# Adding the epsilon of fourteen norms on VectorE instead of GpSimd, with new instruction orders, in a macaron block (MoE feed-forward, Mamba, MoE feed-forward) on eight cores

## The edit

The `tensor_scalar` that adds epsilon to the variance moves from GpSimd to VectorE, right behind the aggregate, and waits there for the aggregate. GpSimd then has one instruction per norm, the power. The semaphore `moment` now counts 2 per norm and `rstd` 1. The orders of all five queues are laid anew; they hold the same steps, except that the product `drive 3 2` goes from GpSimd to VectorE and `drive 4 1` the other way (both 128 x 1024), and that of the first units `1 7, 2 6, 2 7` come back to VectorE while `1 3, 2 2, 2 4` go to GpSimd.

```diff
-            def rstd(mv, rs, moment, needed, done, call):
+            def rstd(rs, moment, needed, done):
                 pool.wait_ge(moment, needed)
-                g_.tensor_scalar(rs, mv, EPS_LN, None, ALU.add).then_inc(done, 1)
-                pool.wait_ge(done, 2 * call + 1)
                 g_.tensor_tensor(rs, rs, mhalf[:, 0:rs.shape[1]], ALU.pow).then_inc(done, 1)
...
-            def stats(src, st, mv, stat, moment, call):
+            def stats(src, st, mv, rs, stat, moment, call):
                 for j, x in enumerate(src):
                     last = v.bn_stats(st[:, j, :], x)
                 last.then_inc(stat, 1)
...
                     last = v.bn_aggr(mv[:, j, :], st[:, j, :])
                 last.then_inc(moment, 1)
+                dve.wait_ge(moment, 2 * call + 1)
+                v.tensor_scalar(rs, flat(mv[:, 0:len(src), 1:2]), EPS_LN, None, ALU.add).then_inc(moment, 1)
...
     "dve": (around the last scans)
-fold 2 14, drive 3 1, fold 2 15, drive 3 0, drive 4 1, join 2, drive 4 2, scan 0 2, scan 0 1, carry 2, scan 0 0,
-carry 1, carry 0, drive 4 0, seen 0 0, drive 3 3, seen 0 1, seen 0 2, scan 0 3, carry 3, seen 0 3, scan 1 0, y_gate
-0, seen 1 0, m_add 0, pre_norm 2, pre_apply 2, scan 1 1, scan 1 2, drive 4 3, seen 1 2, seen 1 1, scan 1 3,
-route_top 2, seen 1 3, route_rest 2, y_gate 1, m_add 1, gate 4 0, pre_norm 3, gate 4 1, gate 4 2, pre_apply 3, gate
-4 3, gate 4 4, route_top 3, route_rest 3, gate 4 5, gate 4 6, gate 4 7, out_norm 4, out_apply 4, gate 5 0, gate 5 1,
+low 3, fade 2, fold 2 10, fold 2 11, drive 2 6, dt_read 3, ratio 3, fold 2 12, join 1, softplus 3, drive 3 2, fold 2
+13, fold 2 14, z_silu, fold 2 15, drive 3 1, drive 3 0, join 2, drive 4 2, scan 0 0, drive 4 0, scan 0 2, scan 0 1,
+carry 2, carry 1, carry 0, drive 3 3, seen 0 0, seen 0 1, scan 0 3, seen 0 2, carry 3, scan 1 0, seen 0 3, scan 1 1,
+y_gate 0, seen 1 0, m_add 0, seen 1 1, pre_norm 2, pre_apply 2, scan 1 2, seen 1 2, route_top 2, drive 4 3, scan 1
+3, seen 1 3, route_rest 2, y_gate 1, m_add 1, gate 4 0, pre_norm 3, gate 4 1, pre_apply 3, gate 4 2, gate 4 3,
+route_top 3, route_rest 3, gate 4 4, gate 4 5, gate 4 6, gate 4 7, out_norm 4, gate 5 0, out_apply 4, gate 5 1, gate
...
     "pool":
-pre_norm 0, pre_norm 1, beta 0, beta 1, out_norm 0, m_norm 0, drive 0 1, out_norm 1, m_norm 1, drive 1 2, drive 1 7,
-out_norm 2, m_norm 2, drive 2 6, drive 2 7, out_norm 3, m_norm 3, drive 3 2, pre_norm 2, pre_norm 3, beta 2, beta 3,
+pre_norm 0, pre_norm 1, beta 0, beta 1, out_norm 0, m_norm 0, drive 0 1, out_norm 1, m_norm 1, drive 1 2, drive 1 3,
+out_norm 2, m_norm 2, drive 2 2, drive 2 4, out_norm 3, m_norm 3, drive 4 1, pre_norm 2, pre_norm 3, beta 2, beta 3,
```

More of the change, by code:

```diff
@@ L49 @@
     "pe": """
[L50 to L74, removed]
-    "act": """
@@ L76 @@
[L76 to L100, removed]
+turn_x 0, columns, logits 0, w1 0 0 0, w1 0 0 1, w1 0 0 2, w1 0 0 3, w1 0 1 0, w1 0 1 1, w1 0 1 2, w1 0 1 3, w1 0 2
@@ new lines @@
+0, w1 0 2 1, w1 0 2 2, w1 0 2 3, w1 0 3 0, w1 0 3 1, turn_cw 0, w1 0 3 2, w2 0 0, w1 0 3 3, base 0, w1 0 4 0, w2 0
+1, w2 0 2, turn_x 1, w2 0 3, turn_x 2, w1 0 4 1, w1 0 4 2, w1 0 4 3, w1 0 5 0, turn_x 3, w1 0 5 1, w1 0 5 2, w1 0 5
+3, w1 0 6 0, w2 0 4, w1 0 6 1, w1 0 6 2, logits 1, w1 0 6 3, w1 0 7 0, w1 0 7 1, w1 0 7 2, w1 0 7 3, w2 0 5, w2 0 6,
+w2 0 7, w1 1 0 0, w1 1 0 1, w1 1 0 2, turn_cw 1, w1 1 0 3, w1 2 0 0, w1 1 1 0, w1 1 1 1, base 1, w1 2 0 1, w1 1 1 2,
+w2 1 0, w1 1 1 3, m_turn 0, w1 1 2 0, w1 2 0 2, w1 1 2 1, in_x 0, w1 1 2 2, turn_cw 2, w1 1 2 3, w1 2 0 3, w1 1 3 0,
@@ new lines @@
+w1 1 3 1, base 2, x_proj 0, w1 1 3 2, w1 1 3 3, dt_proj 0, w2 1 1, w2 2 0, w2 1 2, w1 1 4 0, w1 1 4 1, w1 1 4 2, w1
+1 4 3, turn_cw 3, w1 1 5 0, w1 1 5 1, w1 1 5 2, w1 1 5 3, w1 1 6 0, w1 1 6 1, w2 1 3, w2 1 4, w1 1 6 2, w2 1 5, w1 2
+1 0, w1 1 6 3, w1 2 1 1, w1 1 7 0, w1 2 1 2, w1 1 7 1, w1 2 1 3, w1 1 7 2, w1 2 2 0, w1 1 7 3, w1 2 2 1, w1 2 2 2,
+w1 2 2 3, w2 1 6, w2 1 7, w2 2 1, w1 2 3 0, w1 2 3 1, w1 2 3 2, w2 2 2, w1 2 3 3, w1 2 4 0, w1 2 4 1, w1 2 4 2,
+m_turn 1, w1 2 4 3, w1 2 5 0, w1 3 0 0, in_x 1, base 3, w2 2 3, x_proj 1, dt_proj 1, w2 2 4, w1 2 5 1, w1 2 5 2, w1
@@ new lines @@
+3 0 1, w1 2 5 3, w1 2 6 0, w1 3 0 2, w1 2 6 1, w1 2 6 2, w1 3 0 3, w1 2 6 3, w1 2 7 0, w1 2 7 1, w1 2 7 2, w1 2 7 3,
+w2 2 5, w2 2 6, w2 2 7, w1 3 1 0, w2 3 0, w1 3 1 1, w1 3 1 2, w1 3 1 3, w1 3 2 0, w1 3 2 1, w1 3 2 2, w1 3 2 3, w1 3
+3 0, w1 3 3 1, w1 3 3 2, w1 3 3 3, w1 3 4 0, m_turn 2, w1 3 4 1, w1 3 4 2, w1 3 4 3, in_x 2, w2 3 1, x_proj 2, w2 3
+2, dt_proj 2, w2 3 3, w2 3 4, w1 3 5 0, w1 3 5 1, w1 3 5 2, w1 3 5 3, w1 3 6 0, w1 3 6 1, w1 3 6 2, w1 3 6 3, w1 3 7
+0, w1 3 7 1, w1 3 7 2, w1 3 7 3, w2 3 5, w2 3 6, w2 3 7, heat 0, heat 1, heat 2, m_turn 3, in_x 3, heat 3, heat 4,
@@ new lines @@
+x_proj 3, dt_proj 3, heat 5, heat 6, in_z, heat 7, heat 8, heat 9, ysum 0 0, heat 10, ysum 0 1, ysum 0 2, ysum 0 3,
+out_proj 0, ysum 1 0, turn_x 4, ysum 1 1, w1 4 0 0, w1 4 0 1, logits 2, w1 4 0 2, w1 4 0 3, ysum 1 2, w1 4 1 0, w1 4
+1 1, w1 4 1 2, w1 4 1 3, w1 4 2 0, w1 4 2 1, w1 4 2 2, w1 4 2 3, w1 4 3 0, w1 4 3 1, w1 4 3 2, w1 4 3 3, w1 4 4 0,
+w1 4 4 1, ysum 1 3, w2 4 0, turn_cw 4, w1 4 4 2, out_proj 1, base 4, w1 4 4 3, w2 4 1, w2 4 2, w1 4 5 0, w2 4 3,
+turn_x 5, w1 4 5 1, w1 4 5 2, w1 4 5 3, w1 4 6 0, w1 4 6 1, logits 3, w1 4 6 2, w1 4 6 3, w1 4 7 0, w1 4 7 1, w1 4 7
@@ new lines @@
+2, w2 4 4, w1 4 7 3, w2 4 5, w2 4 6, turn_cw 5, w1 5 0 0, w2 4 7, w1 5 0 1, w1 5 0 2, base 5, w1 5 0 3, w1 5 1 0, w1
+5 1 1, w1 5 1 2, w1 5 1 3, w2 5 0, w1 5 2 0, w1 5 2 1, w1 5 2 2, w1 5 2 3, w1 5 3 0, w2 5 1, w1 5 3 1, w1 5 3 2, w1
+5 3 3, w2 5 2, w1 5 4 0, w1 5 4 1, w1 5 4 2, w1 5 4 3, w1 5 5 0, w1 5 5 1, w2 5 3, w1 5 5 2, w1 5 5 3, w2 5 4, w1 5
+6 0, w1 5 6 1, w2 5 5, w1 5 6 2, w1 5 6 3, w1 5 7 0, w1 5 7 1, w1 5 7 2, w1 5 7 3, w2 5 6, w2 5 7""",
+    "act": """
+split 0, turn_x 0, split 1, split 2, split 3, route_top 0, w1 0 0 0, w1 0 0 1, w1 0 0 2, w1 0 0 3, w1 0 1 0, w1 0 1
@@ new lines @@
+1, w1 0 1 2, w1 0 1 3, w1 0 2 0, w1 0 2 1, w1 0 2 2, w1 0 2 3, split 4, turn_cw 0, w1 0 3 0, split 5, w1 0 3 1,
+split 6, w1 0 3 2, base 0, split 7, w1 0 3 3, w1 0 4 0, turn_x 1, turn_x 2, w1 0 4 1, w1 0 4 2, w1 0 4 3, w1 0 5 0,
+w1 0 5 1, turn_x 3, w1 0 5 2, w1 0 5 3, w1 0 6 0, w1 0 6 1, w1 0 6 2, w1 0 6 3, w1 0 7 0, w1 0 7 1, route_top 1, w1
+0 7 2, w1 0 7 3, w1 1 0 0, w1 1 0 1, w1 1 0 2, turn_cw 1, w1 1 0 3, w1 2 0 0, w1 1 1 0, w1 1 1 1, w1 2 0 1, w1 1 1
+2, base 1, a_setup, m_turn 0, w1 1 1 3, w1 1 2 0, w1 2 0 2, w1 1 2 1, silu 0, w1 1 2 2, w1 1 2 3, turn_cw 2, w1 2 0
@@ new lines @@
+3, w1 1 3 0, base 2, w1 1 3 1, w1 1 3 2, dt_read 0, sp_tanh 0, sp_exp 0, w1 1 3 3, squares 0, w1 1 4 0, w1 1 4 1, w1
+1 4 2, w1 1 4 3, w1 1 5 0, w1 1 5 1, turn_cw 3, w1 1 5 2, w1 1 5 3, w1 1 6 0, w1 1 6 1, fold 0 0, fold 0 1, fold 0
+2, fold 0 3, w1 1 6 2, w1 2 1 0, w1 1 6 3, w1 2 1 1, w1 1 7 0, w1 2 1 2, w1 1 7 1, w1 2 1 3, w1 1 7 2, w1 2 2 0, w1
+1 7 3, w1 2 2 1, w1 2 2 2, w1 2 2 3, fold 0 4, fold 0 5, fold 0 6, fold 0 7, fold 0 8, w1 2 3 0, w1 2 3 1, w1 2 3 2,
+w1 2 3 3, w1 2 4 0, w1 2 4 1, m_turn 1, w1 2 4 2, w1 2 4 3, w1 2 5 0, w1 3 0 0, fold 0 9, silu 1, fold 0 10, fold 0
@@ new lines @@
+11, fold 0 12, fold 0 13, fold 0 14, dt_read 1, sp_tanh 1, sp_exp 1, fold 0 15, squares 1, w1 2 5 1, w1 2 5 2, w1 3
+0 1, w1 2 5 3, w1 2 6 0, w1 3 0 2, w1 2 6 1, w1 2 6 2, w1 3 0 3, w1 2 6 3, w1 2 7 0, w1 2 7 1, w1 2 7 2, w1 2 7 3,
+fold 1 0, fold 1 1, fold 1 2, fold 1 3, base 3, fold 1 4, fold 1 5, w1 3 1 0, w1 3 1 1, w1 3 1 2, w1 3 1 3, w1 3 2
+0, w1 3 2 1, w1 3 2 2, w1 3 2 3, w1 3 3 0, w1 3 3 1, w1 3 3 2, w1 3 3 3, w1 3 4 0, m_turn 2, w1 3 4 1, w1 3 4 2, w1
+3 4 3, fold 1 6, fold 1 7, silu 2, fold 1 8, fold 1 9, fold 1 10, fold 1 11, fold 1 12, fold 1 13, dt_read 2, fold 1
@@ new lines @@
+14, sp_tanh 2, sp_exp 2, fold 1 15, squares 2, w1 3 5 0, w1 3 5 1, w1 3 5 2, w1 3 5 3, w1 3 6 0, w1 3 6 1, w1 3 6 2,
+w1 3 6 3, w1 3 7 0, w1 3 7 1, w1 3 7 2, w1 3 7 3, fold 2 0, fold 2 1, fold 2 2, fold 2 3, fold 2 4, m_turn 3, fold 2
+5, fold 2 6, fold 2 7, silu 3, fold 2 8, fold 2 9, fold 2 10, fold 2 11, fade 1, fade 2, dt_read 3, sp_tanh 3,
+sp_exp 3, fold 2 12, squares 3, z_silu, fold 2 13, fold 2 14, decay 0 2, fold 2 15, decay 0 0, scale_u, decay 0 1,
+decay 0 3, decay 1 0, decay 1 3, decay 1 1, decay 1 2, turn_x 4, w1 4 0 0, w1 4 0 1, w1 4 0 2, w1 4 0 3, w1 4 1 0,
@@ L101 @@
+w1 4 1 1, w1 4 1 2, w1 4 1 3, w1 4 2 0, w1 4 2 1, w1 4 2 2, w1 4 2 3, w1 4 3 0, w1 4 3 1, w1 4 3 2, route_top 2, w1
+4 3 3, w1 4 4 0, turn_cw 4, w1 4 4 1, base 4, w1 4 4 2, w1 4 4 3, w1 4 5 0, turn_x 5, w1 4 5 1, w1 4 5 2, w1 4 5 3,
+w1 4 6 0, w1 4 6 1, w1 4 6 2, w1 4 6 3, w1 4 7 0, w1 4 7 1, w1 4 7 2, route_top 3, w1 4 7 3, turn_cw 5, w1 5 0 0, w1
+5 0 1, w1 5 0 2, w1 5 0 3, w1 5 1 0, w1 5 1 1, w1 5 1 2, base 5, w1 5 1 3, w1 5 2 0, w1 5 2 1, w1 5 2 2, w1 5 2 3,
 w1 5 3 0, w1 5 3 1, w1 5 3 2, w1 5 3 3, w1 5 4 0, w1 5 4 1, w1 5 4 2, w1 5 4 3, w1 5 5 0, w1 5 5 1, w1 5 5 2, w1 5 5
@@ L103 @@
     "dve": """
```

(25 more changed lines are left out.)

30 lines of the change are left out of this document (16 added, 14 removed).

## The program it belongs to

```python
def _layernorm(x, axis=-1, eps=1e-05):
    m = jnp.mean(x, axis=axis, keepdims=True)
    v = jnp.var(x, axis=axis, keepdims=True)
    return (x - m) / jnp.sqrt(v + eps)

# _L0_ffn_ref: 8 experts, top 2, D = 128, DFF = 512
w = jax.nn.softmax(xf @ Wg + bg, axis=-1)
top_w, top_idx = jax.lax.top_k(w, K)
top_w = top_w / (top_w.sum(axis=-1, keepdims=True) + EPS_GATE)
cw = jnp.zeros((T, num_experts), xf.dtype).at[jnp.arange(T)[:, None], top_idx].add(top_w)
for e in range(num_experts):
    h = jax.nn.gelu(xf @ W1[e] + b1[e], approximate=False)
    out = out + cw[:, e:e + 1] * (h @ W2[e] + b2[e])
out = (out - out.mean(-1)) / jnp.sqrt(out.var(-1) + EPS_LN) * gamma + beta

# _L0_attn_ref: Mamba, D_INNER = 256, D_STATE = 16, 4 taps of convolution
h = exp(dt * A) * h + dt * B * u          # for each token
y = (sum over states of h * C + D_param * u) * silu(z)

x = x + 0.5 * _L0_ffn_ref(_layernorm(x), ...)
x = x + _L0_attn_ref(_layernorm(x), ...)
x = x + 0.5 * _L0_ffn_ref(_layernorm(x), ...)
```

## Baseline

| | |
|---|---|
| time, median of 3 runs | 262.31 us (261.21 to 264.43) |
| time of the profiled execution | 262.84 us |
| its span, slowest core (all cores 257.5 to 260.9) | 260.9 us |
| busy PE / DVE / ACT / POOL | 218.0 / 197.3 / 191.5 / 39.2 us |
| granted TensorE clock, slowest core (0.924), other cores | 0.932 to 0.952 |
| VectorE idle until TensorE has filled `work` for a gate | 16.3 us, 15 times |
| VectorE idle until the power of a norm: `f_rs`, `o_rs` | 2.5 us in 3 waits, 1.6 us in 2 waits |
| TensorE's heat matmuls idle until a scan on VectorE | 11.2 us, 3 times |
| TensorE idle until ScalarE's gelu | 7.6 us, 7 times |

### One profiled run, no edit

How to read it: one execution, slowest core, us unless ns; L and a number is a source line. 1 busy time by engine, 2 the same in 40 slices (tenths; PEclk the granted TensorE clock), 3 DMA queues, 4 the chain that set the end, 5 groups by cost and what they waited for, 6 DMA issues and landing times. The chain is left out here.

```text
span 260.9 us, 4679 instructions; the slowest of 8 cores (257.5 to 260.9 us)
## 1 busy us (share of the span) xinstructions
PE 218.0 (84%) x1497; PEld 191.9 (74%) x1497; DVE 197.3 (76%) x578; ACT 191.5 (73%) x454; POOL 39.2 (15%) x59
## 2 busy tenths in 40 slices
...
DMA packets 11796, 17.03 MB, mean 65 GB/s; under 512 B 1806, under 2 KB 7932, under 8 KB 11772
## 3 DMA queue, kind: packets, MB, share of 16 engines
...
...
## 5 line engine op out<-in xcount | busy, mean ns | idle before, releaser
L966 ACT ACTIVATE hid<-work,cols 128x256 f32<-128x256 f32 (+1 forms) x192 | 69.7, 447 | 18.9 <-PE work L1079 12.6
L1160 PE MATMUL work<-w,hid 128*128 128x128 f32 x640 | 78.1, 277 | 0.7 <-DVE acc L724 0.6
L1160 PEld LDWEIGHTS work<-w,hid 128*128 128x128 f32 x640 | 74.3, 192 | 2.9 <-DVE acc L724 1.2
L1077 PE MATMUL work<-x_hi,w_hi 128*128 128x256 f32 x128 | 42.6, 333 | 11.0 <-ACT hid L966 7.6
L1033 ACT ACTIVATE p_y<-after,a_neg 128x256 f32<-128x256 f32 x96 | 40.7, 465 | 13.3 <-DVE drive L854 12.9
L724 DVE SCALAR_TENSOR_TENSOR acc<-work,cw,acc 128x128 f32<-128x128 f32 x80 | 24.7, 344 | 17.9 <-PE work L1160 16.3
L1078 PE MATMUL work<-x_lo,w_hi 128*128 128x256 f32 x128 | 37.8, 295 | 0.0
L1079 PE MATMUL work<-x_hi,w_lo 128*128 128x256 f32 x128 | 37.7, 295 | 0.0
L854 DVE SCALAR_TENSOR_TENSOR drive<-p_y,drive 128x256 f32<-128x256 f32 x96 | 35.7, 416 | 2.1 <-ACT p_y L1033 2.0
L1077 PEld LDWEIGHTS work<-x_hi,w_hi 128*128 128x128 f32 x128 | 26.1, 204 | 14.7 <-ACT hid L966 8.1
L443 POOL TENSOR_TENSOR drive<-dtu,bc 128x512 f32<-128x512 f32 x10 | 17.7, 1798 | 65.9 <-DVE dtu L833 40.8
...
## 6 DMA issues: line engine op xcount, KB each, us to landing
...
```

Of the source, the lines that this page charges most:

```text
L966: s.activation(hid_part(f, e, m), bank(("w1", f, e, m))[:, 0:P * PASSES[f][1]], ACT.Gelu, bias=b1_col[:, e * M + m:e * M + m + 1]).then_in ...
L1077: t_.matmul(dst, hi_w, hi_x, start=first, stop=False)
L1160: last = t_.matmul(bank(step)[:, j * D:j * D + D], hid_part(f, e, m)[:, j * P:j * P + P], w2[:, e, m, :], start=m == 0, stop=m == M - 1)
```

## Forecast, written ahead of the run

No single engine bounds the kernel: VectorE from the middle to the last scan, TensorE in the last 30 us. Sum: 262.3 - 0.2 (last norm) - 1.3 (orders) + 0.5 = 261.3 us, range 258.0 to 265.0 in 8 of 10 cases.

## Timing with the edit

The kernel now needs 1.2% more time.

The changed kernel takes 265.65 us (median of 20 runs, 263.86 to 266.84) against 262.27 us before; the ratio is 1.0125 with a 95% interval of 1.0096 to 1.0155. It is slower, by about 3.3 us. (Medians here are of all runs, ratios leave disturbed runs out, so the two can differ by some tenths of a percent.) The profiled execution has a span of 264.1 us on its slowest core (core 4; the eight lie between 259.7 and 264.1, with granted clocks of 0.917 to 0.941; before they were 257.5 to 260.9 and 0.924 to 0.952).

A forecast was written before the change was run, and what follows sets the result against it.

The forecast's parts named there:

- The new orders gain 1.3 us: Last 36 us and 130 to 165 us: better weave returns a fifth of TensorE's idle time, 2 us, less about 0.7.
- TensorE has only expert work there that it can catch up while the routing is waited for: Pass 4: its norm comes one scan and one product later, but TensorE can catch up; no loss priced.
- The strongest way to the other side: VectorE's 2.8 us more lie wholly in its bound stretches, and pass 4's later norm leaves TensorE idle: 265 us.
- Around the last scans no order gets more out of VectorE: Before pass 4's routing: VectorE does the same work, with only 1.2 us idle in 20, so no gain.
- The earlier exponential takes its table loads off the gelus: Routing: its exponential comes earlier, so its table loads no longer fall on the gelus behind it; no size given.
- The last norm ends 0.2 us sooner: Very end, nothing hides the norm: 0.41 us for the GpSimd add becomes 0.19 us on VectorE, about 0.2 us gained.
- All other adds cancel to nothing, within half a microsecond: Other norms: 0.5 us gained where exposed, 0.5 to 1 us lost to fuller VectorE; nothing, within half a microsecond.

## Looking back

### Why the prediction was wrong

The forecast was 261.3 us, with a range of 258.0 to 265.0, and a likeliest case a little faster. The kernel takes 265.65 us, 1.25% (0.96 to 1.55%) more than before.

**The main cause is the new order of the second half of the kernel, and in it the places of the heat matmuls.** With the steps of all queues from the last Mamba unit on put back into the old order, and the epsilon on VectorE and the first half as changed, the loss was gone (ratio 1.0003, 0.9963 to 1.0043). With nothing but seventeen steps of TensorE's queue put back, the heats among them, it fell from 1.25% to 0.49% (0.11 to 0.86%); the same steps laid the new way into the kernel before cost 0.59% (0.20 to 0.97%). The rest of the second half's loss lies, by the traces, in a load that comes late and in TensorE's backlog at the end; no run changes either by itself.

Point by point:

- *The new orders gain 1.3 us: a better weave gives back a fifth of TensorE's idle time, less something for where it fails.* This is the step that failed. That the orders decide was right, the sign was wrong: the orders alone, with the epsilon left on GpSimd, cost 0.9% (0.47 to 1.32%), about 2.4 us. I had put the gain on idle time without reading one stage for what the new order does there. The first feed-forward was 0.7 and 1.7 us shorter in the two traces with its new order and the epsilon on GpSimd, but not in the three with the epsilon moved as well (161.9 to 162.4 us, 162.1 before); the second half took more than that back.
- *The heats were not in the sum at all.* They give no result, so I counted them as nothing. In the kernel before, four of them bridge the wait for the last unit's norm, and a fifth the wait for its split. With one less ahead of the turn and none behind it, TensorE stood idle for 2.51 and 1.02 us where it had been idle for 1.61 and 0.16 us, the granted clock fell ahead of the projection, and the stage's 30 matmuls took 8.00 us at a clock of 0.64, against 5.23 us at 1.00. The projection stands in the chain: `u_sb`, the step sizes, the scans all wait for it. On the mean of the cores the stage grew from 7.4 to 9.1 us, the largest single piece of the loss; with the old heat places in the changed kernel it was 7.1 us on all eight cores. The trace of before had it, in a stretch that none of the rows I went by covers: the clock was 1.00 in this stage on six of eight cores, and the new order took the heats away. The Trainium skill, "TensorE: Matmul & The Clock Gate", Part 1, says that TensorE's clock is set by how busy it has been of late. The traces here agree: with more idle time ahead of it the stage had low clock on six cores of eight in the old kernel with the new places, and on all eight in the changed one, for two before.
- *TensorE has only expert work there that it can catch up while the routing is waited for.* This failed, for 0.8 us. With the norm of pass 4 one scan and one product later, its normalised tokens come 32.5 us behind the step sizes instead of 30.3, while the routing weights come at 44.4 us instead of 44.7 (cores without the waits below). So TensorE has 11.9 us instead of 14.4 for expert work ahead of the weights: 85 matmuls were done in the stage ahead of them instead of 97. What it has not done by then is added to an end that TensorE sets, and the last feed-forward took 29.9 us instead of 29.1. The strongest way to the other side had TensorE idle for the later norm. From the step sizes to the weights it was idle for 15.1 us on the cores without a wait, and for 13.5 to 15.2 us before, on most cores 14.3. So there was some of that; what shows at the end is the twelve matmuls left over.
- *Around the last scans no order gets more out of VectorE.* On the cores without a wait the new order got 0.3 us out of it (44.4 us from the step sizes to the routing weights, before 44.7). On the mean it lost 0.7 us, and in two waits that I had not thought of. The DMA queue's order puts the load that the first of the `seen` products needs last, and VectorE waited 0.8 to 1.4 us for it on four of eight cores, before on none. On three of these the clock stayed at 1.2 GHz for 23.9 us instead of 20.1 to 20.5, and VectorE waited another 0.7 to 1.1 us for the sums over the states. Those four cores need 45.5 to 46.7 us. With the whole second half in the old order no core waited.
- *The earlier exponential takes its table loads off the gelus.* It was given no price, and no gain shows: ScalarE loads 24 tables in either kernel, the two of this routing 3.2 and 1.6 us ahead of the weights where it was 5.8 and 3.6 us.
- *The last norm ends 0.2 us sooner.* Right: 1.17 us from the aggregate to the last sum, 1.38 us before. Over the whole last feed-forward the moved epsilon gives back more, 0.5 us in the new orders (29.9 against 30.4 us, on every core) and 0.2 to 0.3 us in the old ones.
- *All other adds cancel to nothing, within half a microsecond.* Too low. I had said that each of them is shorter on GpSimd than the last one, of 0.37 us; one took 1.10 us and two 0.38 and 0.39. On VectorE they cost 1.9 us of busy time, not 2.8. Stages with a norm in them grow: 43.5 us from the sum of pass 0 to that of pass 1 on cores at full clock, where the new orders without the moved add have 42.9 us. From 52 to 90 us before, which lies in this stretch, VectorE is busy for only 26.9 of 38 us, so that its load is the reason is not shown. In the new orders the epsilon is worth 0.24 to 0.35% (ratios 1.0049 against 1.0025, and 1.0125 against 1.009), well under a microsecond. These differences are smaller than their intervals.

**What stays open** is how much the moved epsilon costs in the old orders. Alone it came to 1.0% (0.5 to 1.5%), 1.3 to 3.9 us, which is clear of the half microsecond that I allowed. The same adds made in addition, with GpSimd's kept, came to 0.28% (-0.03 to 0.59%), and with the new order in the first half and the old one in the second the moved epsilon cost nothing (1.0003). The first two traces show nearly the same stages. Part of either is clock again: the norm ahead of the last unit takes 2.9 us instead of 2.7, and four and six cores have the low clock in the projection, for two before. That this makes the rest of the 1.0% is argued, not shown. The effects do not add up either: 1.0% and 0.9% alone, 1.25% together.

The strongest way to the other side, priced at 265 us, named VectorE's load and the later norm. That its time was near the measured one is luck: of its two reasons the first is the smaller, and the second cost its time mainly as work left for the end. The heats and the late load are in neither.
